# Cross-attention on one core: a unit's scores ahead of an older unit's values on TensorE

### Which function is being tuned?

```python
q = split_heads(x @ w_q, 20)                       # 20 heads of 32
k, v = split_heads(text @ w_k, 20), split_heads(text @ w_v, 20)
out_text = sdpa(q, k, v)                           # softmax(q k^T / sqrt(32)) v
k_ip, v_ip = split_heads(ip @ w_k_ip, 20), split_heads(ip @ w_v_ip, 20)
out_ip = sdpa(q, k_ip, v_ip, mask=mask_ip)         # a softmax of its own
out = merge_heads(out_text + out_ip) @ w_out + b_out + x
```

### What was edited?

On TensorE the scores of unit i come before the values of unit i-3 instead of after them. On VectorE the low part of unit u's values is made one step later in the program, after the maxima of the next scores instead of ahead of them. The loop on VectorE gets one step more for the last of these, and finish is kept from running in that step.

```diff
@@ tensor
-                if is_unit(i - VALUED):
-                    value(i - VALUED)
                 if is_unit(i):
                     score(i)
+                if is_unit(i - VALUED):
+                    value(i - VALUED)
@@ vector
-            for i in range(LAST):
+            for i in range(LAST + 1):
                 s, r = i - SCORED, i - TURNED
                 if is_unit(s):
                     read_scores(s, 0)
                     read_scores(s, 1)
                     ip_max(s)
+                if is_unit(i - 1 - VALUED):
+                    att_low(i - 1 - VALUED)
                 if is_unit(r):
                     turn(r, 0)
                 if is_unit(i):
                     q_low(i)
                 if is_unit(r):
                     turn(r, 1)
-                if is_unit(i - OUT):
+                if is_unit(i - OUT) and i - OUT < ENDING:
                     finish(i - OUT)
                 if is_unit(s):
                     reciprocals(s)
-                if is_unit(i - VALUED):
-                    att_low(i - VALUED)
```

More of the change, by code:

```diff
@@ L508, in _ @@
                         ending(k, J)
+                if is_unit(i):
+                    score(i)
                 if is_unit(i - VALUED):
                     value(i - VALUED)
-                if is_unit(i):
-                    score(i)
             pe.wait_ge(att_lo_done, UNITS)
```

### Where does the old version spend its time?

The page is one execution under the profiler, slowest core; times in us unless marked ns, Lnnn a source line. Parts: engine busy times, 40 slices in busy tenths (PEclk is TensorE's granted clock), DMA queues, the critical chain, the costliest instruction groups (busy, mean ns, idle before and its releaser), DMA issues.

```text
span 916.4 us, 25416 instructions
## 1 busy us (share of the span) xinstructions
PE 865.7 (94%) x9274; PEld 674.2 (74%) x9274; DVE 660.8 (72%) x1053; ACT 620.4 (68%) x2933; POOL 452.0 (49%) x412
## 2 busy tenths in 40 slices
PE   6979667899999999999999999999999999999987
PEld 5778555677777777777777777777777777777755
DVE  5542466687787787787877877877878778878751
ACT  4143577667778777777677777777786877776730
POOL 4110244565555564564655655646555646556330
PEclk9979788799999999999999999999999999999999
DMA  6686555578778778877787778787777868677674
GB/s 217 190 277 234 151 127 110 123 184 208 179 200 217 184 194 216 203 172 204 191 206 196 193 199 212 180 208 185 197 214 188 211 173 205 174 206 171 165 181 141
DMA packets 83127, 173.74 MB, mean 190 GB/s; under 512 B 17212, under 2 KB 24668, under 8 KB 82748
## 3 DMA queue, kind: packets, MB, share of 16 engines
q1 hardware_dynamic: 83004, 172.14, 72.0%
HBM read 62.63 MB, written 24.90 MB: 96 GB/s over the span
## 4 chain that ended last, share of the span: by engine, by line
PE 78%; ACT 5%; issue 5%; POOL 4%; DMA 3%; DVE 3%; SPq 2%; POOLq 0%; DVEq 0%; ACTq 0%
PE s_bank L447 12%; PE q_bank L423 11%; PE q_bank L424 9%; PE q_bank L425 9%; PE o_bank L478 8%; PE o_bank L479 8%; PE o_bank L480 8%; PE pv_bank L463 7%; ACT probs L606 4%; POOL probs L821 3%; SPq L300 1%; DMA x_raw<-xT 1%; DMA raw<-wo 1%; DMA by_key<-blocks 1%; PE s_bank L377 1%
## 5 line engine op out<-in xcount | busy, mean ns | idle before, releaser
L606 ACT ACTIVATE probs<-s_bank,top 128x120 f32<-128x120 f32 x1280 | 444.2, 398 | 176.1 <-DVE ip_s L732 176.1
L606 ACT ACTIVATION_READ_ACCUMULATOR probs<-s_bank,top 128x1 f32 x1280 | 313.4, 245 | 0.0
L821 POOL TENSOR_TENSOR probs<-probs,shares 128x960 f32<-128x960 f32 x160 | 283.5, 1794 | 0.0
L827 POOL TENSOR_TENSOR x_lo<-x_raw,x_hi 128x512 fp32r<-128x512 f32 x80 | 101.8, 1282 | 294.9 <-ACT x_hi L593 294.8
L756 DVE STREAM_TRANSPOSE blocks<-probs 128x1024 f32<-128x1024 f32 x160 | 197.7, 1236 | 7.0 <-POOL probs L821 6.9
L730 DVE TENSOR_REDUCE top<-s_bank 128x8 f32<-128x960 f32 x160 | 184.3, 1152 | 14.5 <-PE s_bank L447 7.8
L423 PE MATMUL q_bank<-x_lo,wq_hi 128*128 128x512 f32 x400 | 171.5, 429 | 0.0
L424 PE MATMUL q_bank<-x_hi,wq_lo 128*128 128x512 f32 x400 | 162.2, 406 | 0.0
L425 PE MATMUL q_bank<-x_hi,wq_hi 128*128 128x512 f32 x400 | 162.0, 405 | 0.0
L447 PEld LDWEIGHTS s_bank<-keys,q_hi 32*128 32x128 f32 x2560 | 110.4, 193 | 55.0 <-issue 50.4
L447 PE MATMUL s_bank<-keys,q_hi 32*128 32x128 f32 x2560 | 130.0, 283 | 21.8 <-ACT probs L606 17.7
(11 more groups left out here) (111 smaller groups left out, 1004.8 us busy)
## 6 DMA issues: line engine op xcount, KB each, us to landing
by_key<-blocks SPq DMA_DIRECT2D x640, 128.0 KB, 2.5
x_raw<-xT SPq DMA_DIRECT2D x81, 256.0 KB, 3.2
residual<-xT SPq DMA_DIRECT2D x75, 256.0 KB, 3.6
outT<-out_sb SPq DMA_DIRECT2D x75, 256.0 KB, 3.3
raw<-wk SPq DMA_DIRECT2D x8, 320.0 KB, 4.8
raw<-wv SPq DMA_DIRECT2D x8, 320.0 KB, 5.1
raw<-wkip SPq DMA_DIRECT2D x8, 320.0 KB, 3.2
raw<-wvip SPq DMA_DIRECT2D x8, 320.0 KB, 7.6
```

The lines of the kernel that those rows point to most:

```text
L606: last = nc.scalar.activation(probs[:, u % 2, j, rt, 0:TEXT], s_bank[:, j, at:at + TEXT], ACT.Exp, bias=top[:, u % 2, j, rt:rt + 1], accum ...
L821: nc.gpsimd.tensor_tensor(part, part, shares[:, slot, 0, 8 * half:8 * half + 8].unsqueeze(2).to_broadcast([P, 8, TEXT]), ALU.mult).then_in ...
```

### What were the times without the change?

| What | Before |
|---|---|
| median of the runs | 916.14 us |
| profiled execution, its own time | 919.32 us |
| its span in the trace | 916.4 us |
| mean granted TensorE clock | 0.968 |
| busy share PE / VectorE / ScalarE / GpSimd | 94 / 72 / 68 / 49% |
| chain that ended last, share of PE | 78% |

### What happened to the run time?

The edit cost 1.5% of the run time.

The changed kernel took 930.6 us (median of four, 928.41 to 931.37) against 916.42 us: a ratio of 1.015, 95% interval 1.0133 to 1.0168. It is slower by 14.2 us. The two traced executions differ by 12.3 us in span, since the traced one of before was itself about 3 us above its median.

The account below looks back on a forecast made before the run. The prediction took TensorE to set the steady pace, with the new loop tying its unit at 9.7 us and already binding the first units. It summed 916.1 + 2 + 5 - 1 = 922 us, range 916.5 to 928.

Parts of the forecast that it names:

- The loop: Steady stretch after the swap: scores, values, projection, q_hi and eight exponentials sum to 9.7 us with hand-overs, TensorE's own unit length.
- its steady term: Steady stretch: no gain, a loss of 0 to 0.1 us a unit, likeliest 0.03, over 72 units: about 2 us.
- the loop's term for the projection: Steady loop: the projection on TensorE takes 3.69 us, from 504.99 to 508.68.
- q_hi and the exponentials: Steady loop: ScalarE's copy q_hi and the exponentials after the projection take 3.37 us, from 509.06 to 512.43.
- the hand-overs: Steady loop: two hand-overs add some 0.15 us, estimated from gaps of that order.
- The first units: Units without output projection, where the loop already binds: values hidden before come on top, a loss of 5 us.
- The number of values in the loop: First units: in about five of the seven waits of q_hi for the projection, the values come on top.
- their price: First units: each piece of values that comes on top costs 1.02 us or somewhat more.
- The end: End of the kernel: the last scores and their probabilities come 1.02 us earlier, minus 1 us.
- ScalarE's wait for the values: ScalarE, before its next maxima: the wait should hide, since q_hi will wait for the projection anyway; no size given.

### Why the forecast had the right direction and less than half the size

**The main cause is TensorE's order.** The forecast was 6 us of loss, 922 us; the loss was 14.2 us. With the scores ahead of the values, the values stand inside a loop: scores, values, projection, q_hi (ScalarE's copy of the projected queries), eight exponentials, next scores. Before, they stood outside it, just ahead of the scores. In the first units, those of steps 0 to 7, TensorE waited there anyway; in the steady ones, steps 8 to 79, the loop without them is some 8.8 us (9.79 less the 1.02 us of values, an estimate) and stayed below TensorE's own 9.72 us. Three runs show it. With the old order put back in the first eight steps alone the ratio to the kernel before fell from 1.015 to 1.0059; with four of the eight exponentials moved ahead of q_hi from step 8 on, and the new order kept, it fell to 1.0096; with both it was 1.0000 (0.9982 to 1.0017). VectorE's half of the change by itself gave 1.0004 (0.9987 to 1.0021). So about 8 us of the 14 come from the first units and about 5 from the steady ones; the traces have 8.3 and 5.4 us. The forecast had 5 and 2 us: both terms were too small, by 3.3 and 3.4 us of the traces.

**The loop was named rightly; its steady term was too small.** The forecast summed the loop to 9.7 us, equal to TensorE's own unit, and allowed 0.03 us a unit or 2 us in all. The trace after has 9.79 us for loop and unit alike, 0.07 us more than before; steps 8 to 79 took 5.4 us more. The step that failed is the loop's term for the projection. The forecast put it at 3.69 us, from a start in the chain (the waits followed back from the last instruction) and an end in the timeline (the instructions by their own times). The two views place the start of the same matmul of the kernel before 0.07 us apart, the chain at 504.99 and the timeline at 504.92:

```profile
504.92 0.50 PE L423 MATMUL q_bank<-x_lo,wq_hi 128*128 128x512 f32 x1
```

In the kernel after the timeline alone has 3.77 us. The other terms nearly cancel: q_hi and the exponentials took 3.34 us and not 3.37, the hand-overs 0.17 us (0.03 + 0.14) and not 0.15. Where two paths tie, a term short by 0.08 us was the steady loss.

**The first units were missed by as much: 5 us forecast, 8.3 us in the traces.** The number of values in the loop, five, was right. The step that failed is their price: 1.02 us was the steady duration, and in the first units each took about 1.9 us. Windows of the kernel after over two of these five and one steady piece of values (us, length, then busy us of TensorE and its weight loads, VectorE, ScalarE and GpSimd, then granted clock, DMA share and GB/s):

```profile
129.23:131.12 1.89, 1.89 (x34) 0.67 (x33) 1.85 (x3) 0.00 (x0) 1.89 (x2) 0.50 0.47 98
...
178.29:180.18 1.89, 1.89 (x34) 0.67 (x33) 1.85 (x3) 0.00 (x0) 1.89 (x2) 0.50 0.27 56
503.60:504.62 1.02, 1.02 (x33) 0.48 (x33) 0.98 (x1) 0.00 (x0) 1.02 (x2) 1.00 1.09 233
```

The granted clock is 0.50 over these values of the first units and 1.00 over the steady ones. The five together are 9.4 us of the chain, where the forecast had 5.1 us. Less than that shows, 8.3 us, for the work around them changed too: the projections of steps 4 to 7, for one, took 20.7 us in all before and 19.5 us after, as less of them ran at the lower clock. A single unit does not show the sum: from scores to scores those of steps 3 to 6 took 10.31, 11.85, 9.15 and 11.87 us before and 12.88, 11.37, 12.89 and 11.32 us after. The forecast's words "or somewhat more" left room for a higher price but put no figure on it.

**The end brought 0.3 us, not 1 us.** The last scores do come earlier, but the last blocks still had to be transposed and moved. The chain after passes there through the VectorE subtraction in its new place, ahead of the transposes (0.68 us at 888.45); yet with VectorE's half of the change alone the end took 41.4 us, the shortest of all. The ends of the six traced kernels, before, after and the four experiments, lie between 41.4 and 43.8 us, so this term is not settled.

**That ScalarE's wait for the values would hide was right.** It is 146.8 us in total (69 waits, from 200 to 870 us), in place of the 146.6 us (69 waits) that ScalarE had waited for the maxima before. It hides, since q_hi still waits 0.29 us for the projection after the exponentials ahead of it. The head start of the scores brought nothing here: ScalarE, which works in program order, first copied the older unit's values (504.73) and began the exponentials at 505.22, 0.29 us after the first maxima were there (504.93).

### What carries over to other kernels?

Before two pieces of work on one engine are swapped, add up the loop that each would stand in: work that stands in the shadow of a loop is free, and inside the loop it counts whole, so that it costs what the loop then exceeds the engine's own pace by (0.07 us a unit in the steady stretch here). Where the loop then ties with the engine's own pace, take all durations from one view, because a mismatch of 0.08 us times 72 units is 6 us. And price a piece at the clock of its new place, not of its old one.

### What did the runs show of the hardware?

By the timeline the same 32 value matmuls took 1.09 to 1.10 us in the first units before and 1.89 to 1.96 us after the swap. Before, they began within 1.7 us of the end of a projection whose last matmuls ran at full pace (0.23 us from matmul to matmul). Now they follow scores for which TensorE had stood idle 3.5 us in each unit:

```profile
127.16 0.33 PE L447 MATMUL s_bank<-keys,q_hi 32*128 32x128 f32 x4 [3.51 <-ACT probs L606]
...
129.16 1.96 PE L463 MATMUL pv_bank<-by_key,values 64*32 64x256 f32 x32
```

By the granted clock, 0.50, these ran at 1.2 GHz, and the steady ones, at 1.00, at 2.4 GHz. In this unit the fall does not come within the idle time. Over the 3.51 us of it (123.65 to 127.16) the granted clock reads 1.00, over the first 0.89 us of the scores 0.99, and only from 128.10 us on 0.50; within the next projection, from 134.97 us, it reads 1.00 again. The Trainium skill ("TensorE: Matmul & The Clock Gate", Part 1) gives half the clock as the state of an idle TensorE. The trace has the two levels, but in this unit the fall comes about 0.9 us after the work had begun again. The place of the fall differs from unit to unit (the next unit's scores took 1.56 us and not 2.07); the values lie behind it in all five, at 0.50 to 0.52.

The kernel before has such falls too, as in the scores that follow 2.49 us of idle time (eight score matmuls take 0.42 us at 128.82 and 0.70 us at 129.18), but its values, ahead of the idle time, ran at 1.00 in all five units. With the old order put back in the first units they took 1.09 to 1.10 us again. So a swap that changed no matmul made 32 of them a unit about 1.8 times as long, because they now stand behind the idle time instead of ahead of it.
